# A two-layer graph block on eight cores: taps of a convolution loaded and rounded in more parts, its products reordered, and large operations moved from GpSimd to VectorE

## The edit

The taps come in four transfers (5, 4, 4, 4 taps), each tap sum part waits for its own transfer alone, and odd and even taps are rounded in two parts each. Item 1, the small vectors and the bias rows are loaded by ScalarE's queue. The convolution's passes are taken apart: `terms` issues one of the three kinds of product (HH, HL, LH) for one part, so a block of high by high products waits only for rounded values, and the kinds are interleaved with the gates and the work of other items in a new order. The high part of the first convolution's output comes from ScalarE, out of PSUM. Gate banks are shared differently (the z gate takes over the bank half of hn). GpSimd keeps memsets, constants and the small powers; the subtractions for `cv_lo`, `c2_sl`, `c2_wl`, `g_wl`, `h_lo`, one edge product, two state sums and the seven result sums go to VectorE, some roundings and clips of VectorE go to ScalarE, and the memsets of `dl` and `dr` are dropped, those of `lr` moved to GpSimd. The order of all lists is new.

```diff
-PASSES = EVEN + ODD + EVEN
-HEAD_TAPS = 9
-HEAD_SUMS = (HEAD_TAPS + 1) // 2
+LOADS = ((0, 5), (5, 9), (9, 13), (13, 17))
+SUM_PARTS = ((0, 3), (3, 5), (5, 7), (7, 9))
+ODD_PARTS, EVEN_PARTS = ((0, 4), (4, 8)), ((0, 5), (5, 9))
+HH, HL, LH = range(3)
...
-        def c1_hi(eng, b):
-            k, g = divmod(b, G)
-            eng.wait_ge(c1_done, b + 1)
-            rounded(eng, cv_hi[k][:, 0, g, REACH:REACH + H], c1[k][:, g, 1:1 + N:2]).then_inc(c1_hi_done[b], 1)
-
         def c1_lo(eng, k):
-            for g in range(G):
-                eng.wait_ge(c1_hi_done[G * k + g], 1)
+            eng.wait_ge(c1_done, G * (k + 1))
+            eng.wait_ge(c1_hi_done, G * (k + 1))
...
-        def taps_rounded(eng, part):
-            eng.wait_ge(head_loaded, 16)
-            eng.wait_ge(rest_loaded, 16)
-            rounded(eng, c2_wh[:, tap_parts[part], :], c2_w[:, tap_parts[part], :]).then_inc(taps_split[part], 1)
-
-        def taps_rest(eng, part):
-            eng.wait_ge(taps_split[part], HI)
-            eng.tensor_tensor(c2_wl[:, tap_parts[part], :], c2_w[:, tap_parts[part], :],
-                              c2_wh[:, tap_parts[part], :].bitcast(fp32), ALU.subtract).then_inc(taps_split[part], 1)
+        def odd_rounded(eng, part):
+            eng.wait_ge(taps_loaded[2 * part], 16)
+            eng.wait_ge(taps_loaded[2 * part + 1], 16)
+            rounded(eng, c2_wh[:, odd_parts[part], :], c2_w[:, odd_parts[part], :]).then_inc(odd_split[part], 1)
+
+        def odd_rest(eng, part):
+            eng.wait_ge(odd_split[part], HI)
+            eng.tensor_tensor(c2_wl[:, odd_parts[part], :], c2_w[:, odd_parts[part], :],
+                              c2_wh[:, odd_parts[part], :].bitcast(fp32), ALU.subtract).then_inc(odd_split[part], 1)
...
             load_x(0)
-            load_x(1)
-            sp.dma_start(smalls[:, :], small).then_inc(small_loaded, 16)
-            sp.dma_start(bias_rows[0:Q + 1:Q, :], bias_in.broadcast_to([2, SE_EVEN])).then_inc(bias_loaded, 16)
-            sp.dma_start(c2_w[:, 0:HEAD_TAPS, :], w_head).then_inc(head_loaded, 16)
             sp.dma_start(mids[:, :], mid).then_inc(mid_loaded, 16)
-            sp.dma_start(c2_w[:, HEAD_TAPS:, :], w_rest).then_inc(rest_loaded, 16)
+            for n, taps in enumerate((w_taps0, w_taps1, w_taps2, w_taps3)):
+                sp.dma_start(c2_w[:, LOADS[n][0]:LOADS[n][1], :], taps).then_inc(taps_loaded[n], 16)
...
             last.then_inc(pads_made, 1)
+            for k in range(PAIRS):
+                last = pool.memset(lr[k][:, :, :, :], 0.0)
+            last.then_inc(dist_zero, 1)
+            pool.wait_ge(dist_zero, 1)
+            for k in range(PAIRS):
+                pool.memset(lr[k][:, :, 1, LR - 4:LR - 2], -0.5)
+                last = pool.memset(lr[k][:, :, 0, LR - 2:LR], -0.5)
+            last.then_inc(dist_consts, 1)
             rstd1_(0)
             rstd1_(1)
             norm_consts()
-            sums_rest(pool, 0)
-            sums_rest(pool, 1)
-            d_lo(pool, 0)
+            gate_consts()
             rstd1_(2)
             rstd1_(3)
-            taps_rest(pool, 1)
-            gate_consts()
-            h_rest(pool, 1)
-            c1_lo(pool, 1)
-            gate_rest(pool, 1)
-            gate_rest(pool, 2)
-            h_rest(pool, 2)
-            h_rest(pool, 3)
-            d_lo(pool, 1)
-            new_state(pool, 0)
-            new_state(pool, 1)
             rstd2_(0)
-            edge_product(pool, 3)
             rstd2_(1)
             rstd2_(2)
             imag_(0)
+            rstd2_(3)
             imag_(1)
-            rstd2_(3)
             imag_(2)
             imag_(3)
-            result(pool, 0, 1)
-            result(pool, 0, 0)
-            result(pool, 1, 0)
-            result(pool, 1, 1)
-            result(pool, 2, 0)
-            result(pool, 2, 1)
-            result(pool, 3, 0)
...
+            def c1_hi(b):
+                k, g = divmod(b, G)
+                act.wait_ge(conv1_mm, b + 1)
+                act.wait_ge(norms_made, 1)
+                act.activation(cv_hi[k][:, 0, g, REACH:REACH + H], ps_cols(BANK_CONV1[b])[:, 0:N:2], ACT.Relu,
+                               scale=bn_s[:, 0:1], bias=bn_b[:, 0:1]).then_inc(c1_hi_done, 1)
...
+            act.dma_start(x_in[1][:, :, :], x[1]).then_inc(x_loaded[1], 16)
+            act.dma_start(smalls[:, :], small).then_inc(small_loaded, 16)
+            act.dma_start(bias_rows[0:Q + 1:Q, :], bias_in.broadcast_to([2, SE_EVEN])).then_inc(bias_loaded, 16)
             h_cols(act, 0)
             h_cols(act, 1)
+            h_rounded(act, 0)
             c1_cols(0)
             c1_cols(1)
-            c1_hi(act, 0)
-            sums_rounded(act, 1)
-            taps_rounded(act, 0)
+            c1_hi(0)
+            c1_hi(1)
+            odd_rounded(act, 0)
             d_hi(act, 0)
-            h_rounded(act, 0)
-            taps_rounded(act, 1)
+            even_rounded(act, 0)
+            even_rounded(act, 1)
+            sums_rounded(act, 3)
             h_rounded(act, 1)
+            odd_rounded(act, 1)
+            sums_rounded(act, 2)
...
+            def tap_sums(part):
+                first, end = SUM_PARTS[part]
+                dve.wait_ge(taps_loaded[part], 16)
+                if first == 0:
+                    dve.tensor_copy(c2_s[:, 0, :], c2_w[:, 0, :])
+                    first = 1
+                dve.tensor_tensor(c2_s[:, first:end, :], c2_w[:, 2 * first:2 * end - 1:2, :],
+                                  c2_w[:, 2 * first - 1:2 * end - 2:2, :], ALU.add).then_inc(sums_split[part], 1)
...
-            for k in range(PAIRS):
-                dve.memset(dl[k][:, :].bitcast(fp32), 0.0)
-                dve.memset(dr[k][:, :].bitcast(fp32), 0.0)
-                last = dve.memset(lr[k][:, :, :, :], 0.0)
-            last.then_inc(dist_zero, 1)
-            dve.wait_ge(dist_zero, 1)
...
-            tap_sums_head()
+            tap_sums(0)
             sums_rounded(dve, 0)
-            tap_sums_rest()
-            c1_hi(dve, 1)
+            sums_rest(dve, 0)
+            tap_sums(1)
+            sums_rounded(dve, 1)
+            emb_(0)
+            c1_d(dve, 0)
             c1_lo(dve, 0)
-            c1_d(dve, 0)
+            emb_(1)
+            tap_sums(3)
+            d_lo(dve, 0)
+            tap_sums(2)
             moments1(2)
-            taps_rest(dve, 0)
-            emb_(0)
-            emb_(1)
-            moments1(3)
+            odd_rest(dve, 0)
             embedding(0)
             xn1_(2)
+            moments1(3)
+            h_rest(dve, 1)
+            gate_rounded(dve, 1)
+            sums_rest(dve, 2)
+            sums_rest(dve, 1)
             h_rest(dve, 0)
-            gate_rounded(dve, 0)
+            xn1_(3)
+            sums_rest(dve, 3)
+            odd_rest(dve, 1)
+            even_rest(dve, 0)
+            even_rest(dve, 1)
+            gate_rest(dve, 1)
+            messages_out(dve, 0)
+            emb_(2)
+            h_rest(dve, 2)
             gate_rest(dve, 0)
-            h_cols(dve, 2)
-            xn1_(3)
-            emb_(2)
-            gate_rounded(dve, 1)
-            h_rounded(dve, 2)
-            h_rounded(dve, 3)
+            edge_product(dve, 0)
+            c1_lo(dve, 1)
+            edge_product(dve, 1)
+            hb_sum(dve, 0)
+            messages_out(dve, 1)
+            gate_rest(dve, 2)
...
+            def terms(out, w_hi, w_lo, v_hi, v_lo, term, parts, start, stop):
+                for n, (m, shift) in enumerate(parts):
                     of = slice(shift, shift + H)
-                    last = product(out, w_hi, w_lo, cv_hi[k][:, source, :, of], cv_lo[k][:, source, :, of],
-                                   start=(m == 0), stop=(m == end_of - 1))
-                    if n == EVEN - 1:
-                        last.then_inc(common_mm, 1)
-                if end == PASSES:
+                    last = pe.matmul(out, (w_lo if term == LH else w_hi)[:, m, :], (v_lo if term == HL else v_hi)[:, :, of],
+                                     start=(start and n == 0), stop=(stop and n == len(parts) - 1), skip_group_check=True)
+                return last
+
+            def conv2_common(k, part, term):
+                pe.wait_ge(c1_hi_done, G * (k + 1))
+                pe.wait_ge(pads_made, 1)
+                pe.wait_ge(sums_split[part], SUMS_LO if term == LH else SUMS_HI)
+                if term == HL:
+                    pe.wait_ge(c1_lo_done[k], 1)
+                last = terms(ps_cols(BANK_COMMON[k]), c2_sh, c2_sl, cv_hi[k][:, 0], cv_lo[k][:, 0], term,
+                             [(m, m) for m in range(*SUM_PARTS[part])],
+                             part == 0 and term == HH, part == len(SUM_PARTS) - 1 and term == LH)
+                if part == len(SUM_PARTS) - 1 and term == LH:
+                    last.then_inc(common_mm, 1)
+
+            def conv2_odd(k, part, term):
+                pe.wait_ge(d_split[k], D_LO if term == HL else D_HI)
```

(247 more changed lines are left out.)

323 lines of the change are left out of this document (122 added, 201 removed).

## The program it belongs to

```python
def reference(x, adj, ...):            # x (32, 256, 128), adj (32, 256, 256), all float32
    h = relu(layernorm(x))
    x = x + layer0(h, adj, ...)
    h = relu(layernorm(x))
    return x + layer1(h, adj, W_a, bias)

def layer0(x, mask, ...):
    xc = transpose(x)                                   # (B, 128, 256)
    h = relu(bn1(conv1d(xc, conv1_w, pad=0)))           # 1 tap
    h = bn2(conv1d(h, conv2_w, pad=8))                  # 17 taps, 128 x 128 each
    x_conv = transpose(relu(h + xc))
    s = x @ w_se.T + b_se                               # 3 columns
    A = exp(-squared_distance(s, s)) * mask
    msg = relu(x @ w_msg.T + b_msg)
    x_in = concat([x_conv, A @ msg], -1)
    gi, gh = x_in @ w_ih.T + b_ih, x @ w_hh.T + b_hh    # each split in r, z, n
    r, z = sigmoid(gi_r + gh_r), sigmoid(gi_z + gh_z)
    n = tanh(gi_n + r * gh_n)
    return (1 - z) * n + z * x

def layer1(x, adj, W_a, bias):
    Xp = x @ W_a
    A = Xp @ transpose(Xp)
    mag = norm(A, axis=2)
    A = A / (mag * transpose(mag))
    e = where(A >= 0, A, -0.2 * A)
    att = softmax(where(adj > 0, e, -9e15))
    return elu(att @ x + bias)
```

## The kernel as it stood

| what | value |
| --- | --- |
| time, median of 3 runs | 83.33 us (82.68 to 83.5) |
| profiled execution: time / span of the slowest core | 83.14 us / 81.3 us |
| spans of the eight cores | 79.2 to 81.3 us |
| PE busy | 69.8 us (86%) |
| DVE busy | 64.1 us (79%), 210 instructions |
| ACT busy | 40.4 us (50%) |
| POOL busy | 33.9 us (42%), 70 instructions |
| chain that ended last | DVE 32%, PE 32%, ACT 10%, DMA 9%, issue 6% |
| transfer of the last 8 taps in that chain | 3.69 to 11.31 us |
| POOL: rest of the differences, 516 columns | 2 of 1642 ns |
| POOL: rest of the even taps, 1152 columns | 2841 ns |
| POOL: state sums of items 0 and 1, 256 columns | 2 of 888 ns |

### Its profile

How to read it: one execution, slowest core, us unless ns; L and a number is a source line. 1 busy time by engine, 2 the same in 40 slices (tenths; PEclk the granted TensorE clock), 3 DMA queues, 4 the chain that set the end, 5 groups by cost and what they waited for, 6 DMA issues and landing times.

```text
span 81.3 us, 1554 instructions; the slowest of 8 cores (79.2 to 81.3 us)
## 1 busy us (share of the span) xinstructions
PE 69.8 (86%) x470; PEld 63.2 (78%) x470; DVE 64.1 (79%) x210; ACT 40.4 (50%) x114; POOL 33.9 (42%) x70
## 2 busy tenths in 40 slices
PE   2999895949579999979999899997999988999900
PEld 2999485939459889959999799997997556899700
DVE  5997549999963738597872986699999899999980
ACT  6001617640813175324846215303657989999910
POOL 6038474499990002970230503914003843022660
PEclk9999999999995699999999999999999999999995
DMA  0789999996000000000000000000000000000123
GB/s 13 137 138 257 271 329 260 301 300 257 11 0 0 0 0 0 4 0 0 0 8 0 4 0 0 0 0 0 8 0 0 4 0 0 0 0 0 60 73 133
DMA packets 2604, 5.22 MB, mean 64 GB/s; under 512 B 290, under 2 KB 1700, under 8 KB 2596
## 3 DMA queue, kind: packets, MB, share of 16 engines
q1 hardware_dynamic: 2596, 5.12, 22.4%
HBM read 4.60 MB, written 0.52 MB: 63 GB/s over the span
## 4 chain that ended last, share of the span: by engine, by line
DVE 32%; PE 32%; ACT 10%; DMA 9%; issue 6%; SPq 3%; POOL 3%; DVEq 0%; POOLq 0%; ACTq 0%
DMA raw<-w_rest_dram 9%; PE bank L940 7%; PE bank L942 6%; PE bank L941 6%; DVE g_wl L321 4%; ACT adjT L508 3%; PE bank L1086 3%; DVE xn L784 3%; POOL gru L277 2%; ACT edge L518 2%; DVE xn L780 2%; DVE c_d L229 2%; PE bank L983 2%; PE bank L967 2%; DVE hn L749 1%
## 5 line engine op out<-in xcount | busy, mean ns | idle before, releaser
L940 PE MATMUL bank<-cv_hi,c_wh 128*128 128x256 f32 x34 | 11.0, 323 | 1.1 <-POOL cv_lo L239 1.1
L946 PE MATMUL bank<-ident 128*128 128x128 f32 x46 | 8.9, 363 | 1.5 <-POOL ident L401 1.5
L942 PE MATMUL bank<-cv_hi,c_wl 128*128 128x256 f32 x34 | 10.1, 298 | 0.0
L941 PE MATMUL bank<-cv_lo,c_wh 128*128 128x256 f32 x34 | 10.0, 295 | 0.0
L946 PEld LDWEIGHTS bank<-ident 128*128 128x128 f32 x46 | 8.2, 272 | 1.6 <-POOL ident L401 1.5
L940 PEld LDWEIGHTS bank<-cv_hi,c_wh 128*128 128x128 f32 x34 | 6.8, 201 | 1.3 <-POOL cv_lo L239 1.3
L941 PEld LDWEIGHTS bank<-cv_lo,c_wh 128*128 128x128 f32 x34 | 6.9, 202 | 0.1
L942 PEld LDWEIGHTS bank<-cv_hi,c_wl 128*128 128x128 f32 x34 | 6.9, 202 | 0.0
L940 PE MATMUL bank<-cv_hi,c_sh 128*128 128x256 f32 x18 | 5.4, 298 | 0.8 <-issue 0.8
L239 POOL TENSOR_TENSOR cv_lo<-c_d,cv_hi 128x516 fp32r<-128x516 f32 x2 | 3.3, 1642 | 5.2 <-DVE cv_hi L204 4.1
L942 PE MATMUL bank<-cv_hi,c_sl 128*128 128x256 f32 x18 | 5.1, 284 | 0.0
(11 more groups left out here) (168 smaller groups left out, 243.9 us busy)
## 6 DMA issues: line engine op xcount, KB each, us to landing
adjT<-adj_t_dram SPq DMA_DIRECT2D x2, 512.0 KB, 9.9
adj_in<-adj_dram SPq DMA_DIRECT2D x2, 512.0 KB, 11.7
raw<-w_head_dram SPq DMA_DIRECT2D x1, 576.0 KB, 6.2
g_w<-w_gates_dram SPq DMA_DIRECT2D x1, 576.0 KB, 9.7
x_in<-x_dram SPq DMA_DIRECT2D x4, 128.0 KB, 5.5
raw<-w_rest_dram SPq DMA_DIRECT2D x1, 512.0 KB, 7.6
out_dram<-msg SPq DMA_DIRECT2D x4, 128.0 KB, 2.6
mids<-mid_dram SPq DMA_DIRECT2D x1, 130.0 KB, 6.6
```

What stands on the lines that cost most here:

```text
L940: pe.matmul(out, w_hi, v_hi, start=start, stop=False, skip_group_check=shared)
L941: pe.matmul(out, w_hi, v_lo, start=False, stop=False, skip_group_check=shared)
L942: return pe.matmul(out, w_lo, v_hi, start=False, stop=stop, skip_group_check=shared)
L946: pe.matmul(bank[:, n, 0:P], ident[:, :], ident[:, :], start=True, stop=True)
```

## Expected

The prediction took TensorE to bound layer 0, starved while VectorE and GpSimd prepare split operands. Waits -2.5, clock -1.0 and layer 1 +0.6 sum to -2.9 us, from 83.3 to 80.4 us, range 77.8 to 83.4.

## On the chip

Run time went down by 4.8%.

The changed kernel takes 79.25 us (median; three of four executions took 79.06 to 79.37) against 83.22 us: a ratio of 0.9524, 95% interval 0.9458 to 0.959, so 4.0 us faster. The fourth execution took 82.31 us, with one core at a granted clock of 0.935; slower executions of this kind are left out of all ratios. The profiled execution took 79.06 us; its slowest core spans 77.2 us (before 81.3), the others 74.5 to 77.0.

A forecast was written before the change was run, and what follows sets the result against it.

The forecast's parts named there:

- two engines hindering each other: Layer 0: a 384-column gate rest takes VectorE 2.88 us beside busy GpSimd; about 2 us excess read as mutual hindrance.
- 2.5 us out of 3.4 us of waits: Layer 0: TensorE's waits for split operands total 3.4 us; the change was taken to remove 2.5 us of them.
- All three waits of 1.5, 1.1 and 0.8 us: Layer 0, TensorE: 1.5 us for a gate-weight rest, 1.1 for a GpSimd-made rest, 0.8 at the convolution's start.
- the longest wait: Layer 0: TensorE waits 1.5 us for a 384-column gate-weight rest, which takes VectorE 2.88 us beside busy GpSimd.
- The number of matmuls: Whole kernel, TensorE: claimed to stay the same under the change.
- a stretch at low clock: After layer 0's thin stretch: 5 us at granted clock 0.66 loses 1.7 us, of which 1.0 was to be regained.
- high products first: Layer 0: high products run before the rests exist, helping remove TensorE's waits; no separate size given.
- Seven result sums on VectorE: Layer 1: seven sums at 0.29 us, 2.0 us in all, mostly fitting in short waits; 0.6 us charged.
- The strongest way to the other side: VectorE becomes the bound, early high-by-low blocks stall TensorE, clock still falls: near 84.5 us; slower outcome given 0.11.

## Afterwards

### Why the prediction was right, and what it missed

The change made the kernel 4.0 us faster (79.25 us, ratio 0.952); the forecast was 80.4 us with a range of 77.8 to 83.4.

**The main cause: GpSimd no longer holds VectorE up.** The prediction read the 2.88 us of a 384-column subtraction as two engines hindering each other. It is so: after the change the same operation lasts 0.56 us. Moving GpSimd's large operations to VectorE in the kernel before, with all else as it was, gave a ratio of 0.967 (2.8 us), and VectorE's busy time rose by 0.8 us only for 21 operations that last 10.6 us. Putting GpSimd subtractions of the old sizes back into the changed kernel, with a result that nobody reads, took it from 0.952 to 1.012 of the kernel before, 5.0 us, more than the whole gain. The two numbers differ; a likely reason, which no run shows, is that the changed kernel's VectorE list carries the moved work too and has less room for waits.

The profiled cores divide the gain of layer 0. This is the time from the first transposes of item 0 to the last transposes of the new state, on the cores whose granted clock stayed at 1.00 in between:

| kernel | such cores | us |
| --- | --- | --- |
| before | 4 | 54.6 to 55.4 |
| before, GpSimd's large operations on VectorE | 6 | 51.5 to 52.6 |
| changed, first pair of the convolution in whole passes | 8 | 51.2 to 51.3 |
| changed | 5 | 49.2 to 49.3 |

Some 3 us are GpSimd's relief, 2.0 us are the new order of the products, and under 1 us is the rest.

**The waits of TensorE.** The prediction took 2.5 us out of 3.4 us of waits. All three waits of 1.5, 1.1 and 0.8 us went, and smaller ones in the same part, so this term was too small: between the first transpose of item 0 and the last transposes of the new state the slowest core went from 56.5 to 50.5 us, 6.0 us less, for which the prediction had 3.5 (2.5 of waits and 1.0 of clock). The reading of the longest wait was right in part only: with GpSimd relieved and nothing else changed, the operation that TensorE waited 1.5 us for took 0.56 and not 2.88 us, and the wait was still 1.3 us, as a subtraction of 1152 columns stood ahead of it on VectorE. This wait went with the new order. The number of matmuls did not quite stay, as the prediction had it: six warm-up matmuls on the identity, 12 of 470 records, were dropped; what that gave was not measured.

**The start: a step that the prediction left out.** It had no term for the loads that went to ScalarE's queue. They cost time. On the slowest core the 1 KB of bias rows took 5.54 us beside the taps, VectorE stood 2.3 us for them, the first transposes began at 8.7 and not 7.2 us, and TensorE's clock stood at 0.59 of full speed from 8 to 11.5 us. Five of the eight cores began as late; the other three began at 7.3 to 7.6 us. With those three loads back on SyncE, ahead of the taps, the changed kernel took 76.6 us, a ratio of 0.919 and 3.5% less than with them on ScalarE. The two errors, too little for layer 0 and nothing for the start, have opposite signs; that the total comes within 1.2 us of the forecast is luck in that they partly cancel.

**The clock.** The prediction gave back 1.0 of 1.7 us for a stretch at low clock. That stretch (0.66 from 23 to 28 us, on four of eight cores) went on all cores, but on three cores, the slowest among them, a dip came at the start; on the slowest one 3.5 us at 0.59, and 4.5 us at 0.94, are (1 - 0.59) x 3.5 + (1 - 0.94) x 4.5 = 1.7 us again. On that core nothing was regained. Such a dip costs less than this sum says: over layer 0 the cores with a dip took 55.9 to 56.5 us where the others took 54.6 to 55.4 before, and 50.5 to 50.6 against 49.2 to 49.3 us after, so some 1.1 to 1.3 us. The late start alone does not bring it: two cores of the changed kernel began at 8.6 and 8.7 us and kept the full clock. With the loads put back the dip was gone, and all eight cores had a clock of 0.988 to 1.000.

**The order of the products.** The prediction named high products first among its reasons, with no price of their own. With whole passes for the first pair the changed kernel had a ratio of 0.963, and the interval overlaps that of 0.952. With the loads back on SyncE the same edit cost 3.2% (2.5 us; 0.948 against 0.919, intervals apart). The order is a real second cause, worth 2.0 us of layer 0 on cores at full clock, with the late start too. In the time of the changed kernel it hardly shows, because its three slowest cores lost over 1 us to the clock dip, and no core of the whole-pass kernel had that dip in its profiled execution.

**Layer 1.** Seven result sums on VectorE were feared to cost up to 2.0 us and charged with 0.6. From the last transposes of the new state to the end it went from 17.6 to 18.0 us: 0.4 us. This step held.

**The strongest way to the other side**, VectorE becoming the bound, did not come: it was busy for 58.8 of 77.2 us. With idle GpSimd work added it was what starved TensorE (VectorE 5.00 of 5.0 us from 23 to 28 us, TensorE 3.81). The forecast put this way near 84.5 us; its own terms add up to 84.8 us.

What stays open: the four tap transfers and finer rounding were not tried alone, and how much of the loss with added GpSimd work came through GpSimd's own small powers behind it was not measured, nor why some cores had the clock dip and others with the same waits did not.

### What to carry to other kernels

Read the mean time of one form of VectorE instruction against its column count, and lay its slow instances over GpSimd's timeline: where they end with a GpSimd operation, the work on GpSimd is not free, and moving it to VectorE can cost VectorE far less than the work itself lasts (here 0.8 us for 10.6 us). Order small transfers that the first instructions need ahead of large ones; a second queue beside a megabyte of weights does not bring them sooner. A gain in one part can be hidden in the total by a late start or a clock dip on the slowest core, so compare the same stretch core by core, and test a reordering again after the start is mended.

### What the runs showed of the hardware

- Three VectorE operations on SBUF operands that started during a GpSimd operation on SBUF operands ended 0.3 to 0.4 us behind the latter's end, for 128 to 384 columns of their own: 2.88, 1.26 and 1.55 us (the last for two operations) where it is 0.56, 0.42 and 0.60 otherwise. Two operations of 256 columns with one input in PSUM kept their 0.42 and 0.48 us beside GpSimd subtractions of 384 columns.
- GpSimd waits too: a subtraction of 516 columns that began 0.15 us behind a VectorE subtraction of 1024 columns took 2.09 us, and 1.20 us at another place of the same run.
- A transfer of 1 KB on a second queue took 4.2 us on one core and 5.54 us on the slowest one beside the taps; issued ahead of them in one queue it needed at most 2.2 us on the slowest core and 3.1 us on another.
- The granted clock of TensorE was 0.59 to 0.67 from 8 to 11.5 us on three cores whose first transposes came at 8.5 to 8.7 us. It was 1.00 on the other five, two of which had their first transposes at 8.6 and 8.7 us.
- A dip of this kind cost a core 1.1 to 1.3 us over layer 0, against the cores of the same execution at full clock.
